# A two-layer perceiver: second cross-attention's outputs on 32-column strips, first cross-attention's normalisation on ScalarE

## The chip, the cores and the metric

The kernel runs as one program on one NeuronCore of a Trainium2 chip. A core has TensorE (PE in the profile; PEld are its weight loads), VectorE (DVE), ScalarE (ACT), GpSimd (POOL) and SyncE (SP, which starts the transfers here). Each engine works through its own queue in order, and semaphores order the engines among each other. The metric is the device time of one execution in microseconds (us); less is better.

## The reference

The input `x` has 32 batches of 32 latents of 512 numbers, the context `ctx_768` has 32 batches of 257 rows of 384. Six sublayers follow each other, each on the layer norm of `x` and added to `x`: a cross-attention to the context, a self-attention and a small expert layer, then a second cross-attention, a polynomial attention and a layer of eight experts. The change lies in the two cross-attentions. Cut to what matters:

```python
# first cross-attention: 8 heads of 64, keys from the context and from the latents
xn = layernorm(x, ln_x_g, ln_x_b)                  # x is the context here
kv = concatenate([xn @ Wkv.T, ln @ Wlkv.T], axis=1)
qn, kn = rmsnorm(q, qn_g) * SCALE, rmsnorm(k, kn_g)
attn = softmax(where(mask, einsum('bhid,bhjd->bhij', qn, kn), lowest))
out = einsum('bhij,bhjd->bhid', attn, v) @ Wo.T + bo

# second cross-attention: 16 heads of 32, keys from the context alone
q, k, v = x @ Wq + bq, y @ Wk + bk, y @ Wv + bv    # y is the context
weights = softmax(einsum('bhqd,bhkd->bhqk', q, k) * 32 ** -0.5)
out = einsum('bhqk,bhkd->bhqd', weights, v) @ Wo + bo
```

## The kernel before

`perceiver` runs six stages one after the other with a barrier between them: `latents`, `cross0`, `middle`, `cross1`, `poly`, `experts`. Numbers that enter a product are split into a high and a low half-precision part, and a product is three matmuls (`product`, L102 to L108: high by high, high by low, low by high). The order of work is written by hand: each engine has its own list of steps, and semaphores named by strings join them. Nothing is planned at run time in the two stages of the change.

**First cross-attention, `cross0` (L601 to L1148).** All engines run over `STEPS`, from -2 to 38, and in a step s each does pieces of several batches, since the work on a batch is spread over steps. For batch b VectorE takes statistics of the 256 context rows as two halves of 128 (`stats`, L738, in step b-2): BN_STATS, BN_AGGR and the addition of EPS, each once for a half. GpSimd raises the variance to the power -1/2 (`power`, L696, at the head of step b-1, with one instruction for a half). VectorE normalises the two halves (`norm`, L750, at the head of step b-1; the two instructions of L757), reading the context from `cx` and writing `y`. ScalarE and GpSimd make of `y` the split rows `yb` (`rows_high`, L899; `rows_low`, L706), TensorE turns `y` (`turn_context`, L999), ScalarE scales and shifts it (`affine`, L884), and from it come the keys. The sums of squares of the keys (`squares`, L760) go to GpSimd (`rms`, L711: L713 and the power L715, once for each half), and VectorE scales the keys with them (`key_scale`, L764). Scores, maximum (`softmax_max`), exponentials on ScalarE (`exps`, L918), scaling (`softmax_scale`, L784), and the turned probabilities follow. GpSimd's order in a step is `power`, `rows_low`, `rms` of half 0, `context_low`, `gather_keys`, `rms` of half 1. ScalarE's begins with `exps` and ends with `mix_high` of half 1. SP loads the context of batch b when `norm` of batch b-2 is done (L653).

**Second cross-attention, `cross1` (L1682 to L2016).** `walk` runs a `body` for each of the 32 batches. In body b TensorE computes the scores of batch b-1, the keys of batch b, the values of the first 128 context rows, turns the probabilities of batch b-1, computes the values of the other 128 rows, and then the outputs of batch b-1. VectorE takes the maximum, converts the next context (`high`), scales (`softmax_scale`, L1813), makes the low parts of keys (`key_low`, L1792), values (`value_low`) and probabilities (`probs_low`, L1821, and L1823 for the 257th row), in every other batch a split of weights for the next stage (`next_low`, L1829), and last `out_sum`. GpSimd copies a key column, makes the low part of the next context (`low`, L1756) and the low part of the outputs (`out_low`).

`outputs` (L1985) holds four heads in a product: the weights are 128 columns of values, the moving operand the probabilities of four heads, 128 columns, and of the 128 x 128 result only four 32 x 32 blocks on the diagonal are wanted. This is done for four groups of heads (k), two halves of rows (i) and the three split parts: 24 matmuls, and four more for the 257th row. `out_sum` then gathers the diagonal blocks and adds the bias, with one instruction for each of the four blocks (L1836):

```python
for k in range(CK):
    fs = slice(k * P, (k + 1) * P)
    for i in range(2):
        cs = slice(i * P + k * S, i * P + (k + 1) * S)
        product(pe, by_head(k), (vb[u][:, i, 0, fs], vb[u][:, i, 1, fs]), hl(PT, slice(0, G), cs), k == 0 and i == 0, False, True)
```

In the later stage `poly`, `attend` (L2413) uses products whose weights are 32 columns wide and whose results lie in one of four strips of 32 partitions.

## Time and profile before

| | us |
|---|---|
| median of three runs | 1756.78 |
| the three runs | 1763.71, 1755.2, 1756.78 |
| the profiled execution | 1754.3 |
| its span in the trace | 1752.5 |

| engine | busy us | share of the span |
|---|---|---|
| PE | 1522.9 | 87% |
| PEld | 1063.3 | 61% |
| DVE | 1238.2 | 71% |
| ACT | 905.8 | 52% |
| POOL | 678.2 | 39% |

The sums in this document are made against the profiled execution, 1754.3 us. The busy shares are averages over six stages; for a change in two of them the stretches of these two are read. In a timeline a row has the start in us, the length from the first start to the last end of the instructions merged in it, engine, line, operation, tile written and tiles read, shape, and their count; in brackets stand the engine's idle time before it and what ended that. Matmuls overlap, so that one lasts longer than the step from one to the next. In TensorE's rows 128*32 is the weights' shape and 128x128 behind it the moving operand's.

### The profile page before, as it was taken

Reading aid. Unit: us, or ns where it says so; the run is one execution under the profiler, and the core shown is the slowest. Engines: PE = TensorE matmul, PEld = TensorE weight load, DVE = VectorE, ACT = ScalarE, POOL = GpSimd, SP = SyncE. Lnnn points to the kernel's source line nnn. Section 1 sums busy time; section 2 is a strip of 40 time slices with the busy share of each in tenths; the row PEclk is TensorE's granted clock in tenths of the full one; section 3 lists DMA queues with packets and bytes.
Section 4 is the critical chain, followed back from the end, with each engine's and each line's share of the span. In section 5 each row is a group of like instructions: output and inputs, shape, how many; then the busy total and the mean of one; then the engine's idle time right before and its main releaser. Section 6 shows DMA issues by size and latency. Waiting matters only on the chain. (4 is left out here: it accounts for less than half of the span.)

```text
span 1752.5 us, 44762 instructions
## 1 busy us (share of the span) xinstructions
PE 1522.9 (87%) x17727; PEld 1063.3 (61%) x17727; DVE 1238.2 (71%) x2855; ACT 905.8 (52%) x1954; POOL 678.2 (39%) x792
## 2 busy tenths in 40 slices
PE   6967999999947997799999999699992699989997
PEld 3534666666635775567766776345551578778876
DVE  7858989998846887588888888377775754454441
ACT  5546777777633443355555555133333465555552
POOL 4547777777610210212211211245552323323332
PEclk9979999999979998899999999799995799999999
DMA  6121111111140000022211110300001775565512
GB/s 231 42 64 32 34 47 47 47 47 47 35 175 1 2 2 1 31 86 86 70 57 38 39 31 18 152 1 14 14 14 66 244 218 146 149 183 158 135 33 71
DMA packets 51301, 127.43 MB, mean 73 GB/s; under 512 B 8144, under 2 KB 20784, under 8 KB 51041
## 3 DMA queue, kind: packets, MB, share of 16 engines
q1 hardware_dynamic: 46066, 112.64, 19.7%
q0 software_dynamic: 5008, 11.64, 3.4%
q8 instruction: 157, 2.57, 0.6%
q14 instruction: 70, 0.57, 0.1%
HBM read 110.83 MB, written 15.68 MB: 72 GB/s over the span
## 5 line engine op out<-in xcount | busy, mean ns | idle before, releaser
L106 PE MATMUL e_pGU<-XT,WB 128*128 128x128 f16 x1344 | 232.3, 222 | 14.2 <-issue 9.0
L108 PE MATMUL e_pGU<-XT,WB 128*128 128x128 f16 x1344 | 232.2, 222 | 4.3 <-issue 4.2
L107 PE MATMUL e_pGU<-XT,WB 128*128 128x128 f16 x1344 | 232.2, 222 | 0.0
L2613 DVE SCALAR_TENSOR_TENSOR WB<-raw,WB 128x1024 f16<-128x1024 f32 x96 | 116.2, 1231 | 79.7 <-ACT WB L2764 79.7
L106 PEld LDWEIGHTS e_pGU<-XT,WB 128*128 128x128 f16 x1344 | 133.6, 99 | 21.2 <-issue 18.8
L108 PEld LDWEIGHTS e_pGU<-XT,WB 128*128 128x128 f16 x1344 | 133.7, 99 | 3.2 <-issue 3.2
L107 PEld LDWEIGHTS e_pGU<-XT,WB 128*128 128x128 f16 x1344 | 133.6, 99 | 1.5
L1767 POOL TENSOR_TENSOR XT<-dzo,XT 128x128 f16<-128x128 f32 x32 | 13.7, 428 | 282.8 <-ACT XT L1912 282.8
L2594 POOL TENSOR_TENSOR XT<-e_mf,XT 128x256 f16<-128x256 f32 x84 | 59.1, 704 | 165.4 <-ACT XT L2778 165.4
L715 POOL TENSOR_TENSOR crn<-css,mhalf 128x8 f32<-128x8 f32 x64 | 112.0, 1750 | 5.3
L2764 ACT ACTIVATE WB<-raw 128x1024 f16<-128x1024 f32 x96 | 97.9, 1044 | 14.7 <-PE e_pY L108 13.7
L2731 DVE SCALAR_TENSOR_TENSOR e_mf<-e_pGU,e_sg 128x256 f32<-128x256 f32 x84 | 35.4, 421 | 84.1 <-ACT e_sg L2776 80.4
L1895 ACT ACTIVATE dpr<-dpS,dnm 128x257 f32<-128x257 f32 x128 | 59.1, 474 | 35.3 <-DVE dnm L1805 35.3
L106 PE MATMUL cpP<-cPT,raw 128*128 128x128 f16 x384 | 69.1, 222 | 8.1 <-DVE raw L810 2.3
L106 PE MATMUL cpK<-W,cLT 128*128 128x512 f16 x192 | 74.3, 387 | 1.0 <-POOL cLT L704 1.0
L107 PE MATMUL cpK<-W,cLT 128*128 128x512 f16 x192 | 73.8, 384 | 0.0
L108 PE MATMUL cpK<-W,cLT 128*128 128x512 f16 x192 | 73.8, 384 | 0.0
L923 ACT ACTIVATE probs<-cpS,cnm 128x289 f32<-128x289 f32 x64 | 31.6, 499 | 78.3 <-DVE cnm L782 78.3
L2778 ACT ACTIVATE XT<-e_mf 128x256 f16<-128x256 f32 x84 | 35.0, 417 | 70.8 <-DVE e_mf L2731 70.8
L108 PE MATMUL cpP<-cPT,raw 128*128 128x128 f16 x384 | 68.4, 220 | 0.0
L107 PE MATMUL cpP<-cPT,raw 128*128 128x128 f16 x384 | 68.4, 220 | 0.0
L2776 ACT ACTIVATE e_sg<-e_pGU 128x256 f32<-128x256 f32 x84 | 31.8, 378 | 63.1 <-PE e_pGU L108 62.4
(571 smaller groups left out, 5500.9 us busy)
## 6 DMA issues: line engine op xcount, KB each, us to landing
raw<-in_WE SPq DMA_DIRECT2D x96, 512.0 KB, 5.8
raw<-in_W SPq DMA_DIRECT2D x37, 512.0 KB, 4.6
ctxin<-in_ctx SPq DMA_DIRECT2D x32, 384.0 KB, 3.5
ctxin<-in_ctxT SPq DMA_DIRECT2D x32, 384.0 KB
cv<-vlat SPq DMA_DIRECT2D x32, 96.0 KB
X<-in_x SPq DMA_DIRECT2D x8, 256.0 KB, 8.5
vlat<-vl SPq DMA_DIRECT2D x8, 256.0 KB, 2.0
dv<-vrem SPq DMA_DIRECT2D x128, 0.8 KB
```

What stands on the lines that cost most here:

```text
L106: pe.matmul(out, lh, rh, start=first, stop=False, skip_group_check=shared)
L107: pe.matmul(out, lh, rl, start=False, stop=False, skip_group_check=shared)
L108: return pe.matmul(out, ll, rh, start=False, stop=last, skip_group_check=shared)
L715: pool.tensor_tensor(rn[i][:, :], ss[i][:, :], mhalf[:, 0:H0], ALU.pow).then_inc(sig[f"c0_rn{i}"], 1)
L923: act.activation(pr[:, g, :], pS[:, g, 0:KEYS], ACT.Exp, bias=nm[:, g:g + 1], scale=1.0, accum_out=rsum[:, g:g + 1]).then_inc(sig["c0_exp" ...
L1895: act.activation(pr[:, g, :], pS[:, g, 0:SC], ACT.Exp, bias=nm[:, g:g + 1], scale=SCALE, accum_out=rsum[:, g:g + 1]).then_inc(sig["d_exp"], 1)
L2594: pool.tensor_tensor(mT[:, 1, 2 * g:2 * g + 2, :], mf[g % 2][:, :].rearrange("p (a n) -> p a n", a=2), mT[:, 0, 2 * g:2 * g + 2, :], ALU.s ...
L2613: dve.scalar_tensor_tensor(WB[w][:, 1, a], ring[n][:, :], WS, WB[w][:, 0, a], ALU.mult, ALU.subtract)\
L2731: dve.scalar_tensor_tensor(mf[g % 2][:, :], pGU[g % 2][:, 2 * T:4 * T], 1.0 / WS, sg[g % 2][:, :], ALU.mult, ALU.mult)\
L2764: act.activation(WB[w][:, 0, a], ring[n][:, :], ACT.Copy, scale=WS).then_inc(sig["e_whi"], 1)
L2776: act.activation(sg[g % 2][:, :], pGU[g % 2][:, 0:2 * T], ACT.Silu, scale=1.0 / WS).then_inc(sig["e_sg"], 1)
L2778: act.activation(mT[:, 0, 2 * g:2 * g + 2, :], mf[g % 2][:, :].rearrange("p (a n) -> p a n", a=2), ACT.Copy)\
```

## The change

In `cross1`, `outputs` makes a matmul for each single head: weights of 32 columns, 32 moving columns, and a result in one of four strips of 32 partitions, so that all results together fill one 128 x 128 block (`pOut`). There are 96 of these and 16 for the 257th row. The first 96 wait for the probabilities alone, the last 16 for the tail's low part as well. `out_sum` is one addition over 128 partitions. `low` on GpSimd gets a wait for the scalings of the batch in work (`d_pr`).

In `cross0`, `norm` moves from VectorE to ScalarE, as `Identity` with scale and bias at the head of ScalarE's step; GpSimd's `power` takes one power for both halves and then makes the bias, -mean times the power, with one instruction for each half; it stands at the end of a step for the batch after the next, where it stood at the head of the following step. The statistics of both halves lie in one tile, and EPS is added once. `stats` waits for the `power` of the batch before, and `power` for the `norm` of the batch before, as the tiles are shared.

```diff
@@ -638,8 +638,7 @@
         block = c.enter_context(nc.Block())
-        (st0, mv0, rs0), (st1, mv1, rs1) = st["work"]
-        bn, mv, rs = (st0, st1), (mv0, mv1), (rs0, rs1)
+        bn, mv, rs = sb(c, "cbn", [P, 2, 6]), sb(c, "cmv", [P, 2, 4]), sb(c, "crs", [P, 2, 2])
         maskrow = st["maskrow"]
@@ -694,9 +693,13 @@
             def power(b):
+                pool.wait_ge(sig["c0_stat"], 5 * b + 5)
+                if b:
+                    pool.wait_ge(sig["c0_norm"], 2 * b)
+                pool.tensor_tensor(rs[:, :, 0:1], mv[:, :, 2:3], mhalf[:, 0:2].unsqueeze(2), ALU.pow).then_inc(sig["c0_pow"], 1)
+                pool.wait_ge(sig["c0_pow"], b + 1)
                 for i in range(2):
-                    pool.wait_ge(sig["c0_stat"], 6 * b + 5 + i)
-                    pool.tensor_tensor(rs[i][:, :], mv[i][:, 2:3], mhalf[:, 0:1], ALU.pow).then_inc(sig["c0_rstd"], 1)
+                    pool.tensor_scalar(rs[:, i, 1:2], rs[:, i, 0:1], mv[:, i, 0:1], -1.0, ALU.mult, ALU.mult).then_inc(sig["c0_rstd"], 1)
@@ -722,8 +725,6 @@
             for s in STEPS:
-                if on(s + 1):
-                    power(s + 1)
                 if on(s - 1):
@@ -732,6 +733,8 @@
                     rms(s - 1, 1)
+                if on(s + 2):
+                    power(s + 2)
@@ -739,23 +742,14 @@
                 for i in range(2):
-                    dve.bn_stats(bn[i][:, :], cx[u][:, i, :]).then_inc(sig["c0_stat"], 1)
+                    dve.bn_stats(bn[:, i, :], cx[u][:, i, :]).then_inc(sig["c0_stat"], 1)
+                if b:
+                    dve.wait_ge(sig["c0_rstd"], 2 * b)
                 for i in range(2):
-                    dve.wait_ge(sig["c0_stat"], 6 * b + 1 + i)
-                    dve.bn_aggr(mv[i][:, 0:2], bn[i][:, :]).then_inc(sig["c0_stat"], 1)
-                for i in range(2):
-                    dve.wait_ge(sig["c0_stat"], 6 * b + 3 + i)
-                    dve.tensor_scalar(mv[i][:, 2:3], mv[i][:, 1:2], EPS, None, ALU.add).then_inc(sig["c0_stat"], 1)
-
-            def norm(b):
-                u = b % 2
-                if b >= 2:
-                    dve.wait_ge(sig["c0_T"], b - 1)
-                    dve.wait_ge(sig["c0_ylo"], b - 1)
-                for i in range(2):
-                    dve.wait_ge(sig["c0_rstd"], 2 * b + 1 + i)
-                    dve.tensor_scalar(y[u][:, i, :], cx[u][:, i, :], mv[i][:, 0:1], rs[i][:, 0:1], ALU.subtract, ALU.mult)\
-                       .then_inc(sig["c0_norm"], 1)
+                    dve.wait_ge(sig["c0_stat"], 5 * b + 1 + i)
+                    dve.bn_aggr(mv[:, i, 0:2], bn[:, i, :]).then_inc(sig["c0_stat"], 1)
+                dve.wait_ge(sig["c0_stat"], 5 * b + 4)
+                dve.tensor_scalar(mv[:, :, 2:3], mv[:, :, 1:2], EPS, None, ALU.add).then_inc(sig["c0_stat"], 1)
@@ -841,8 +835,6 @@
             for s in STEPS:
-                if on(s + 1):
-                    norm(s + 1)
                 if on(s - 7):
@@ -881,6 +873,16 @@
         def _(act):
+            def norm(b):
+                u = b % 2
+                act.wait_ge(sig["c0_rstd"], 2 * b + 2)
+                if b >= 2:
+                    act.wait_ge(sig["c0_T"], b - 1)
+                    act.wait_ge(sig["c0_ylo"], b - 1)
+                for i in range(2):
+                    act.activation(y[u][:, i, :], cx[u][:, i, :], ACT.Identity, bias=rs[:, i, 1:2], scale=rs[:, i, 0:1])\
+                       .then_inc(sig["c0_norm"], 1)
+
             def affine(b):
@@ -961,6 +963,8 @@
             for s in STEPS:
+                if on(s + 1):
+                    norm(s + 1)
                 if on(s - 2):
@@ -1709,7 +1713,7 @@
         hl = lambda t, *ix: (t[(slice(None), 0, *ix)], t[(slice(None), 1, *ix)])
-        by_head = lambda k: pO[:, k, :].rearrange("p (j q) -> p j q", j=BPT)
+        pOut = pO[:, 0, :].rearrange("p (k q) -> p k q", k=CK)
         W5, cols5 = st["W5"], st["W5cols"]
@@ -1753,6 +1757,8 @@
                 pool.wait_ge(sig["d_xhi"], b + 1)
+                if b >= 2:
+                    pool.wait_ge(sig["d_pr"], (G + 1) * (b - 1))
                 pool.tensor_tensor(LT[u][:, 1, :, :], xT[u][:, :, :], LT[u][:, 0, :, :], ALU.subtract).then_inc(sig["d_xlo"], 1)
@@ -1831,11 +1837,8 @@
                 dve.wait_ge(sig["d_olo"], b + STARTS["d_olo"])
-                for j in range(BPT):
-                    r = slice(j * S, (j + 1) * S)
-                    dve.tensor_tensor(zo[r, :, :], pO[r, :, r],
-                                      vecs[r, VAT["bv1"]:VAT["bv1"] + CK].unsqueeze(2).broadcast_to([S, CK, S]), ALU.add)\
-                       .then_inc(sig["d_z"], 1)
+                dve.tensor_tensor(zo[:, :, :], pOut, vecs[:, VAT["bv1"]:VAT["bv1"] + CK].unsqueeze(2).broadcast_to([P, CK, S]), ALU.add)\
+                   .then_inc(sig["d_z"], 1)
@@ -1907,7 +1910,7 @@
             def out_high(b):
-                act.wait_ge(sig["d_z"], BPT * b + BPT + STARTS["d_z"])
+                act.wait_ge(sig["d_z"], b + 1 + STARTS["d_z"])
                 sig.passed(act, "act")
@@ -1952,7 +1955,7 @@
                         pe.wait_ge(sig["d_vlo"], 2 * b - 1 + STARTS["d_vlo"])
-                        pe.wait_ge(sig["d_z"], BPT * b - BPT + STARTS["d_z"])
+                        pe.wait_ge(sig["d_z"], b - 1 + STARTS["d_z"])
                 else:
@@ -1985,15 +1988,20 @@
                 pe.wait_ge(sig[f"d_v3_{u}"], 32 * b + (64 - 32 * u))
+                pe.wait_ge(sig["d_ptlo"], 3 * b + 2)
+                for i in range(2):
+                    for n, (a, w) in enumerate(((0, 0), (0, 1), (1, 0))):
+                        for k in range(CK):
+                            for j in range(BPT):
+                                h = slice((k * BPT + j) * HD1, (k * BPT + j + 1) * HD1)
+                                pe.matmul(pOut[j * HD1:(j + 1) * HD1, k, :], vb[u][:, i, a, h], PT[:, w, j, i * P + k * S:i * P + (k + 1) * S],
+                                          start=i == 0 and n == 0 and k == 0, stop=False, skip_group_check=True)
                 pe.wait_ge(sig["d_ptlo"], 3 * b + 3)
                 for k in range(CK):
-                    fs = slice(k * P, (k + 1) * P)
-                    for i in range(2):
-                        cs = slice(i * P + k * S, i * P + (k + 1) * S)
-                        product(pe, by_head(k), (vb[u][:, i, 0, fs], vb[u][:, i, 1, fs]), hl(PT, slice(0, G), cs), k == 0 and i == 0, False, True)
-                for k in range(CK):
-                    m = pe.matmul(by_head(k), v3[u][:, k * P:(k + 1) * P], PTt[:, k * S:(k + 1) * S].unsqueeze(1).broadcast_to([3 * G, BPT, S]),
-                                  start=False, stop=k == CK - 1, skip_group_check=True)
+                    for j in range(BPT):
+                        h = slice((k * BPT + j) * HD1, (k * BPT + j + 1) * HD1)
+                        m = pe.matmul(pOut[j * HD1:(j + 1) * HD1, k, :], v3[u][:, h], PTt[:, k * S:(k + 1) * S],
+                                      start=False, stop=True, skip_group_check=True)
                 m.then_inc(sig["d_o"], 1)
@@ -2010,7 +2018,7 @@
                 turn_probs(B - 1)
-                pe.wait_ge(sig["d_z"], BPT * (B - 1) + STARTS["d_z"])
+                pe.wait_ge(sig["d_z"], B - 1 + STARTS["d_z"])
                 outputs(B - 1, (B - 1) % 2, 0)
```

## Rows read from the trace of the kernel before

**Rows 1.** Busy time: stretch, length, PE, PEld, DVE, ACT, POOL, PEclk, DMA share, GB/s
```profile
313.03:324.08 11.05, 10.48 (x132) 7.01 (x130) 10.06 (x26) 8.06 (x19) 8.79 (x10) 1.00 0.35 102
904.32:916.04 11.72, 11.36 (x139) 8.19 (x140) 10.45 (x24) 6.03 (x19) 2.23 (x3) 1.00 0.11 35
```

**Rows 2.** Timeline of TensorE, second cross-attention: start, length, line, tiles, count [idle <-releaser]
```profile
913.58 0.38 PE L106 MATMUL dpV<-W,KL 128*128 128x512 f16 x1
...
915.30 0.38 PE L108 MATMUL dpV<-W,KL 128*128 128x512 f16 x1
...
916.04 0.22 PE L106 MATMUL dpO<-dPT,dvb 128*128 128x128 f16 x1 [0.36 <-DVE dPTt L1823]
...
917.32 0.22 PE L108 MATMUL dpO<-dPT,dvb 128*128 128x128 f16 x1
...
917.47 0.39 PE L1995 MATMUL dpO<-dPTt,dv 12*128 12x128 f16 x4
...
917.79 0.71 PE L1971 MATMUL dpS<-dk,XT 32*32 32x257 f16 x48
```

**Rows 3.** Timeline of VectorE, second cross-attention
```profile
906.18 1.24 DVE L1836 TENSOR_TENSOR dzo<-dpO,vecs 32x128 f32<-32x128 f32 x4 [0.27 <-PE dpO L1995]
...
907.45 1.23 DVE L1803 TENSOR_REDUCE dmx<-dpS 128x4 f32<-128x1028 f32 x1
...
910.17 1.31 DVE L1813 TENSOR_SCALAR dpr<-dpr,drinv 128x256 f32<-128x256 f32 x2
...
911.60 0.62 DVE L1813 TENSOR_SCALAR dpr<-dpr,drinv 128x256 f32<-128x256 f32 x2
...
912.21 1.65 DVE L1792 SCALAR_TENSOR_TENSOR dk<-dpK,vecs,dk 128x256 f16<-128x256 f32 x4
...
914.37 1.28 DVE L1821 TENSOR_TENSOR dPT<-dpS,dPT 128x512 f16<-128x512 f32 x2
...
915.57 0.33 DVE L1823 SCALAR_TENSOR_TENSOR dPTt<-dPTt,dthird,dpS 12x128 f16<-12x128 f16 x1
```

**Rows 4.** Timeline of GpSimd, second cross-attention
```profile
909.43 1.64 POOL L1756 TENSOR_TENSOR dLT<-ctxin,dLT 128x768 f16<-128x768 f32 x1 [0.82 <-DVE dLT L1786]
```

**Rows 5.** Timeline of TensorE, `attend` of the stage `poly`
```profile
1236.66 0.26 PE L106 MATMUL pl_bO<-pl_pat,pl_v 128*32 128x128 f16 x4
...
1237.29 0.25 PE L108 MATMUL pl_bO<-pl_pat,pl_v 128*32 128x128 f16 x4
```

**Rows 6.** L1107 on TensorE: timeline, then its line view (ns min/median/max)
```profile
305.98 0.28 PE L1107 MATMUL cpO<-cPTt,cv 99*64 99x32 f16 x8
...
L1107 PE MATMUL cpO<-cPTt,cv x256: 177/183/234, 193.3 to 503.8; 99*64 99x32 f16 x128
```

**Rows 7.** Timeline of GpSimd, first cross-attention
```profile
313.36 1.67 POOL L715 TENSOR_TENSOR crn<-css,mhalf 128x8 f32<-128x8 f32 x1
...
315.00 1.07 POOL L699 TENSOR_TENSOR rs<-mv,mhalf 128x1 f32<-128x1 f32 x2
...
317.76 0.25 POOL L713 TENSOR_SCALAR css<-css 128x8 f32<-128x8 f32 x1
...
318.10 1.86 POOL L715 TENSOR_TENSOR crn<-css,mhalf 128x8 f32<-128x8 f32 x1
```

**Rows 8.** Timeline of VectorE, first cross-attention; last, line view of L776
```profile
317.96 0.86 DVE L757 TENSOR_SCALAR cy<-ctxin,mv,rs 128x384 f32<-128x384 f32 x2
...
319.99 0.69 DVE L768 SCALAR_TENSOR_TENSOR ckh<-cpK,crn 128x512 f32<-128x512 f32 x1 [0.44 <-POOL crn L715]
...
322.45 0.27 DVE L748 TENSOR_SCALAR mv<-mv 128x1 f32<-128x1 f32 x2
...
L776 DVE SCALAR_TENSOR_TENSOR khat<-cpKT,vecs,khat x64: 741/747/753, 130.6 to 483.2; 128x512 f16<-128x512 f32 x64
```

**Rows 9.** Timeline of ScalarE, first cross-attention
```profile
313.59 1.01 ACT L890 ACTIVATE cz<-cpT,vecs 128x256 f32<-128x256 f32 x2
...
321.38 0.51 ACT L923 ACTIVATE probs<-cpS,cnm 128x289 f32<-128x289 f32 x1 [2.43 <-DVE cnm L782]
```

## The prediction

> **What bounds the kernel now.** The change touches two stages of 32 batches each, the first and the second cross-attention, so I read these two: first the busy time in one period of each [rows 1], then TensorE's order of time around the outputs of the second [rows 2], what VectorE and GpSimd do in the same batch [rows 3, 4], and last the order of GpSimd, VectorE and ScalarE in the first [rows 7 to 9].
>
 The batch's predecessor starts its outputs at 904.32 (11.72 before the 916.04 of [rows 2]) and its scores 1.75 later, at 906.07; VectorE first makes the four additions of `out_sum` (906.18, 1.24 us) and takes the maximum only at 907.45, though scores end at 906.78; from there its queue runs on until L1823 ends at 915.90 [rows 3], and the next outputs start at 916.04. So the outputs' 1.75 us and the additions both lie on the path that sets the period. In that queue the first two scalings L1813 take 1.31 us and the next two 0.62, in the same shape; under the first two lies GpSimd's L1756, 909.43 to 911.07 [rows 3, 4]. One instruction is held there until the other engine is done.
>
> In the first cross-attention a period takes 11.05 us with TensorE busy for 10.48 [rows 1]. It isn't the bound: the loop goes through GpSimd and VectorE. GpSimd has no break from L715 of the keys' second half (313.36) over the two powers L699, `rows_low` L708 and L713 to the L715 of the next first half, which ends at 319.96 [rows 7]; VectorE has waited 0.44 us for just that and starts L768 at 319.99 [rows 8]; maximum, statistics, scaling and sums of squares follow and release GpSimd's next L713. L715 takes 1.67 us at 313.36 and 1.86 at 318.10; under the second lie VectorE's two normalisations L757, which the change takes away [rows 7, 8].
>
> **The change part by part.**
>
> *Outputs on strips.* Before: 24 products with 128 moving columns, 916.04 to 917.32 for 23 steps, 0.056 us each; 0.15 to the first tail product, 0.32 from there to the scores; 1.75 in all [rows 2]. After: 96 products with 32 columns, in 24 groups of four strips that write different partitions, and 16 tail products in four groups. Do four strips run side by side? `attend` of a later stage does this with 128x32 weights and 128 columns: twelve rows of four, 1236.66 to 1237.29 for eleven of them, 0.057 us for four products [rows 5]. What 32 columns save, L1107 shows: eight products with 32 columns on two strips, 0.28 us from the first start to the last end, of which one product is 0.18 [rows 6]; that leaves 0.10 for three steps of a strip, 0.032 each, weight loads included. The bounds for a group of four are therefore 0.032 (two strips, 32 columns) and 0.057 (four strips, 128 columns). I take 0.033: the step follows the number of columns in both, and L1107 has the change's. 24 x 0.033 = 0.79. Then one change of the array's shape: the old one took 0.15 where a step is 0.056, so 0.10 on top of a short step, 0.12. Tails 4 x 0.033 = 0.13; the scores use the same 32x32 cells, so no second change. Sum 1.04 against 1.75: 0.71 saved. With 0.057 it is 1.37 + 0.12 + 0.23 = 1.72, and nothing is saved here.
>
> *The earlier wait.* The first 96 products now wait for L1821, which ends at 915.65 (914.37 + 1.28), and only the tails for L1823 behind it [rows 3]. TensorE itself is ready after the last product of the values, 915.30, plus one step of 0.215 (913.58 to 915.30 is eight steps), plus 0.10 for the change of shape: 915.62 [rows 2]. The 0.74 from 915.30 to 916.04 become 0.32; 0.42 saved. If L1821 doesn't move, its end plus the 0.14 from L1823's end to the products (915.90, 916.04) is 915.79; then 0.17 of this is lost, 5 us over the stage.
>
> *One addition for four.* Four of 32x128 take 1.24 us, so one of 128x128, with the same elements in a partition, 0.31 [rows 3]. It comes between the outputs' end, 1.2 us after their start, and the scores' end (1.04 + 0.71 = 1.75 after it), and is hidden there. In every other batch a split of weights of 1024 elements stands ahead of it (an estimate from L1821, 0.64 for 512: 1.2 us); it pushes the maximum by 0.3 to 0.7, which the slack below takes.
>
> *The added wait on GpSimd.* `low(b+1)` now waits for the scalings of batch b-1, so L1756 moves from 909.43 to some 912.3 [rows 4]. Queued behind it are `out_low` and the next key's copy, needed after the next outputs, some 3 us later than it ends; TensorE needs its own result in the next batch's keys, and the load that it releases a batch after that. The scalings go from 1.31 to 0.62. L1756 then lies over the four `key_low` L1792 (912.21) [rows 3], which read one tensor in PSUM and one in SBUF. Bounds: nothing, or up to 1.64 if they are held as the scalings were. I take nothing: L776, the same operation on the same kinds of tensors in the first stage, takes 741 to 753 ns in all its 64 places [rows 8], while GpSimd is busy for 8.79 of 11.05 [rows 1].
>
> *Period of the second stage.* VectorE's loop: 1.79 to the maximum where it was 3.13, then 8.20 to the end of L1821, less 0.4 (the exponentials come later than the first scalings) to 0.69, plus 0.14: at most 9.7, or 10.4 behind a split. TensorE's own: 1.04 + (915.62 - 906.07) = 10.59. TensorE sets the end. 11.72 - 10.59 = 1.13; times 31 is 35 us.
>
> *Normalisation on ScalarE, merged statistics.* Off VectorE go two L757, 0.86 [rows 8], ahead of 0.44 of idle time, so they are worth nothing by themselves. What counts is L715 without them: 1.86 to 1.67, 0.19 on the loop. One addition of EPS for two: 0.27 [rows 8] to some 0.16, 0.1; no more, since the scaling behind it needs the exponentials too. On GpSimd two powers (1.07) become one (half of it, 0.55), a wait on itself as between L713 and L715 (0.09), and two small scalings as L713 (0.25 each) [rows 7]: 1.14, 0.07 more. Net 0.2 a batch; I count 27 batches, as fill and loads hold some: 5.5 us. On ScalarE two activations with scale and bias (two of 256 elements take 1.01; with 384 from SBUF 1.0 to 1.4) stand ahead of the exponentials, where it idles 2.43 us [rows 9]; that is their cover, and beyond it each batch would lose what sticks out. The waits that come with it are past when they are reached: ScalarE gets to the normalisation at 318.95 (321.38 less 2.43), when `rows_low`, which it waits for and which ends ahead of L713 at 317.76, is done [rows 7, 9]; `power`, ahead of `rows_low` in GpSimd's queue, waits for a normalisation 5 us old, and `stats`, ahead of the scaling on VectorE, for a `power` as old. TensorE turns the normalised context only behind the scores and nine key products, and SP's load that waits for the normalisation has most of a period in hand. Bounds: from 10 us gained (0.3 a batch) to 3 lost.
>
> **Sum.** 35 + 5.5 = 40.5 us off the profiled execution's 1754.3 (span 1752.5): 1714. The median of the three runs is 1756.8, 0.14% higher; I leave it at 1714.
>
> **The rivals.**
>
> *The strips stay at 0.057 a group*, because something other than columns limits four strips. What is saved is the wait and 0.03, 0.45 a batch, 14, and 5.5: 1735. For it: L1107 has two strips only. Against: the scores get 48 products with smaller cells into 0.71 us, their last one's length included [rows 2].
>
> *The strips take turns*, the slower side. All four use all rows of the array; if a strip could load weights only while the others are still, each of 112 products would take its own 0.032: 3.58 + 0.12 against 1.75, a period of 13.25, 1.53 x 31 = 47 slower, 5.5 back: 1796. It decides from 0.020 us a product on, where outputs of 2.35 us eat all gains. Against it stand [rows 5]: 0.014 a product. The Trainium skill, "TensorE: Matmul & The Clock Gate", in Part 3's section "The mechanism", lets a weight load overlap running matmuls only where the row group differs; by that rule the time is this rival's, and [rows 5], four strips with the same rows, disagree with it.
>
> *VectorE is held after all*: the four `key_low` lose 1.64 to L1756 in its new place. VectorE's loop is then 1.79 + 8.20 - 0.69 + 1.64 + 0.14 = 11.1, with the splits 11.3 on average; 0.4 x 31 = 13 and 5.5: 1735.
>
> *The first stage pays for ScalarE*: if 0.5 us a batch stick out ahead of the exponentials, 15 us lost there: 1754 - 35 + 15 = 1734.
>
> **How the numbers follow.** Forecast, 1703 to 1726: 0.69; strips at 0.057: 0.11; VectorE held: 0.06; first stage pays: 0.05; strips take turns: 0.05; no change to speak of, gains and losses even: 0.04. The range reaches from 1703 (groups at 0.026, 1.33 a batch, 41, and 10 in the first stage) to 1737, which takes in the rivals around 1735. A measurement of this kernel can tell 0.5%, 8.8 us, from no change; faster 0.91, within 0.04, slower 0.05.
>
> **What would show it.** Right: groups of four outputs about 0.03 apart; no wait ahead of them; a period of 10.6 in the second stage; all scalings L1813 near 0.35; every L715 near 1.67 and a period of 10.85 in the first stage. Wrong: groups 0.056 or single products 0.03 apart; TensorE waiting for L1821 by more than 0.2; `key_low` above 0.5; exponentials that start behind the normalisation instead of behind the maximum.

## The result and the profile after

The changed kernel takes 1748.17 us (median of 6 runs), the kernel before 1756.35 in the same runs: a ratio of 0.9951, with a 95% interval of 0.9936 to 0.9967. So 8 us are gained where 40 were forecast, and the time lies outside the range. The profiled execution of after took 1747.29 us.

Where it went is seen stage by stage. From the first to the last maximum of the second cross-attention (31 periods) it was 363.57 us before and is 359.94 now: 3.6 us gained, not 35. A period of the first was 11.06 us and is 11.08. Some 3 us more of the 7 between the two profiled executions lie behind that last maximum (657.4 us before, 654.4 now), almost all of it work that the change leaves alone; the same stretch is 659.2 in e1's execution (below), so nothing is credited for it.

The second stage isn't slow throughout. The starts of its maxima (L1809) lie 12.36, 10.49, 11.0, 10.53, 12.39, 10.5, 10.73, 10.45 and 12.35 us apart, and so on: undisturbed batches take 10.45 to 10.59, which is what was forecast, but 14 of the 31, at first every fourth and later two or three of four, take 12.0 to 14.1. The timeline of TensorE in one of the long ones (start, length, line, tiles, count, idle time before and its releaser; weight loads left out):

```profile
738.81 0.38 PE L108 MATMUL dpV<-W,dLT 128*128 128x512 f16 x1
739.12 0.93 PE L1997 MATMUL dpO<-dPT,dvb 128*32 128x32 f16 x96
739.98 0.27 PE L2003 MATMUL dpO<-dPTt,dv 12*32 12x32 f16 x16
740.12 0.63 PE L1974 MATMUL dpS<-dk,XT 32*32 32x257 f16 x39
742.90 0.31 PE L1974 MATMUL dpS<-dk,XT 32*32 32x257 f16 x9 [2.16 <-issue]
```

Values to outputs 0.31, outputs 0.86, tails 0.14: all as forecast. Then, after 39 of the 48 products of the scores, nothing for 2.16 us. The releaser is "issue": no semaphore, no other engine. The waits of TensorE over the whole stage of after (line waited at, releaser, us in total, times, longest):

```profile
PE dpS L1974 <- issue: 20.2, 10, 2.4
PE dpK L107 <- issue: 2.0, 2, 1.6
PE dpK L108 <- issue: 1.3, 1, 1.3
PE dpK L106 <- issue: 1.0, 2, 0.8
```

That makes 24.5 us in all. In the kernel before, TensorE's one wait in this stage was the known one for L1823 [rows 2]; there was none of this kind:

```profile
PE dpO L106 <- DVE dPTt L1823: 11.2, 30, 0.7
```

The DMA traffic of the moment of the stop, 738 to 744 us in 40 slices (share of the DMA engines, GB/s, queues), shows what arrives then:

```profile
DMA  0000000000000000030000000000000000000000
GB/s 0 0 0 0 0 0 0 0 0 0 0 0 0 0 0 0 0 109 0 0 0 0 0 0 0 5 0 0 0 0 5 0 0 0 0 5 0 0 0 0
q8 instruction: 1, 0.02, 1.0%
```

One packet of the queue "instruction", of 16 KB, which starts in the slice 740.55 to 740.70. Over the whole execution the queue has (packets, MB, share) in before and in after:

```profile
q8 instruction: 157, 2.57, 0.6%
...
q8 instruction: 178, 2.92, 0.7%
```

And the places where TensorE stops have a pattern. Number all its rows in the trace from the start, weight loads, matmuls and its sequencer's own rows (the waits for semaphores among them) together: the stops stand at 14017, 15809, 17601, 19393, 19905, 21185 and so on, always a multiple of 256 apart. So TensorE's program comes in blocks of 256 instructions, one packet each; the count agrees, as after has 5376 rows more than before (41890 and 36514), 21 x 256, and 21 packets more. Each body of the stage now has 450 such rows: 112 products of the outputs make 224 with their weight loads, the 48 of the scores 96, and these 320 pass in some 1.6 us. The boundary of the blocks wanders through the bodies. For twelve of the batches of after, worked out from these rows: where the outputs start, how many instructions later a block begins, how long TensorE takes to use it up, and the distance between two instructions at its end, in us.

```
outputs at  block begins after  used up in  distance at its end
739.12      46                  1.20        2.43
752.05      108                 3.41        0.47
762.92      170                 7.62        0.00
773.58      232                 9.64        0.00
784.10      38                  1.19        1.87
796.44      100                 3.04        0.24
828.17      30                  1.09        1.91
840.49      92                  2.61        0.68
885.32      84                  2.20        1.06
917.84      14                  1.08        2.57
932.46      76                  1.80        1.54
979.80      68                  1.40        1.90
```

TensorE stops at 16 boundaries of this stage (the shortest stop, 0.24, isn't among the 15 waits above). From the entry into a block to the first instruction of the next one it takes 3.0 to 3.9 us at 15 of them, whether the block was used up in 1.1 us or in 3.4; at the 16th, which ends at 1066.80, it takes 4.8, and there the packet too comes a microsecond later than elsewhere. A block that lasts longer than this costs nothing. In the kernel before no 256 rows in a row of this stage passed in less than 8.7 us.

The two stretches that answer to [rows 1] are here a period of the first stage and the whole second one (stretch, length, then PE, PEld, DVE, ACT, POOL busy, PEclk, DMA share, GB/s):

```profile
313.46:324.54 11.08, 10.38 (x131) 6.88 (x129) 9.38 (x22) 9.21 (x21) 8.54 (x12) 1.00 0.34 101
...
731.00:1090.90 359.90, 335.30 (x6908) 239.78 (x6905) 265.75 (x636) 201.28 (x573) 66.94 (x90) 0.98 0.18 53
```

In the second, TensorE is idle for 24.6 us of 359.9, and its granted clock is 0.98. VectorE was freed as planned, in both: 9.38 of 11.08 where it was 10.06 of 11.05, and 265.75 of 359.90 where it was 310.59 of 363.57. In the first stage GpSimd's chain shows why nothing came out (timeline of GpSimd, after):

```profile
311.50 0.25 POOL L716 TENSOR_SCALAR css<-css 128x8 f32<-128x8 f32 x1 [2.03 <-DVE css L756]
311.83 1.65 POOL L718 TENSOR_TENSOR crn<-css,mhalf 128x8 f32<-128x8 f32 x1
313.46 0.69 POOL L699 TENSOR_TENSOR crs<-cmv,mhalf 128x2 f32<-128x2 f32 x1
314.25 0.50 POOL L702 TENSOR_SCALAR crs<-crs,cmv 128x1 f32<-128x1 f32 x2
314.71 1.64 POOL L711 TENSOR_TENSOR raw<-cy,raw 128x768 f16<-128x768 f32 x1
316.44 0.25 POOL L716 TENSOR_SCALAR css<-css 128x8 f32<-128x8 f32 x1
316.77 1.66 POOL L718 TENSOR_TENSOR crn<-css,mhalf 128x8 f32<-128x8 f32 x1
```

The second L718 is at 1.66 where it was 1.86 [rows 7], as forecast. But from the end of the first to `rows_low` it is now 313.46 to 314.71, 1.25, where it was 1.03 (from 315.00 [rows 7] to this row of before):

```profile
316.03 1.64 POOL L708 TENSOR_TENSOR raw<-cy,raw 128x768 f16<-128x768 f32 x1
```

### The profile page after: what moved, and what is told of

The parts are those of the page before. It is cut to its first block and busy times, and to the rows that moved or that the text cites. A ratio compares the mean times of both kernels' runs of the same rounds, so it can differ in the third digit from the quotient of the medians.

```text
span 1745.3 us, 50134 instructions
## 1 busy us (share of the span) xinstructions
PE 1502.1 (86%) x20415; PEld 1046.4 (60%) x20415; DVE 1166.5 (67%) x2663; ACT 944.7 (54%) x2018; POOL 675.2 (39%) x824
## 5 line engine op out<-in xcount | busy, mean ns | idle before, releaser
L718 POOL TENSOR_TENSOR crn<-css,mhalf 128x8 f32<-128x8 f32 x64 | 105.8, 1654 | 5.3
L1798 DVE SCALAR_TENSOR_TENSOR dk<-dpK,vecs,dk 128x256 f16<-128x256 f32 x128 | 53.8, 477 | 14.9 <-ACT dk L1887 14.7
```

The source lines that it names most:

```text
L718: pool.tensor_tensor(rn[i][:, :], ss[i][:, :], mhalf[:, 0:H0], ALU.pow).then_inc(sig[f"c0_rn{i}"], 1)
L1798: dve.scalar_tensor_tensor(khat[u][:, 1, m, 0:FULL], pK[m // 2][:, (m % 2) * FULL:(m % 2 + 1) * FULL], vecs16[:, VAT["bk1"] + m:VAT["bk1"] ...
```

## The experiments

The theory: TensorE runs out of instructions when a block of 256 is used up in less than the 3.3 us or so in which the next one comes. Rivals: the strips disturb the scores behind them by themselves; or it is the larger amount of instructions.

**One part alone.** The kernel before with the change of one stage.

> The kernel before with the second cross-attention's part of the change alone (strips, one addition, the earlier wait). Theory (fetch): TensorE now uses up a block of 256 instructions faster than the next one is there, whenever the burst of outputs and scores falls across a block's boundary; this belongs to the second stage alone. So about 1748 us, as the whole change (1745 to 1752), second-stage periods of 10.5 with one of 12.4 or so among three or four. Rival (spread): the 8 us gained come from both stages, and the stalls of the second stage from what the first stage's new code does to the stream: about 1752 or above, or other stalls.

Measured: 1752.79 us, ratio 0.997 (0.9957 to 0.9984). The stops stand at the same instruction numbers (14017, 15809, 17601, 19393 ...), so they belong to the second stage's code alone; its 31 periods took 357.68 us. The median lies 0.8 us above the theory's range and inside the rival's, but its ratio is not apart from that of the whole change (0.9936 to 0.9967), so the total decides nothing. What its profiled execution (1755.3, the longest of its nine) has over after, 8.2 us, lies outside the periods of both stages: 3.2 us ahead of the first maximum of the first, 2.6 between the two (249.0 from its last maximum to the first of the second, 246.4 in after) and 4.8 behind the second; the second stage itself is 2.3 shorter. Other kernels show these 249.0 as well (e3, e7, e10), with the same work there; why some executions are longer in it stays open.

> The kernel before with the first cross-attention's part alone (normalisation on ScalarE, merged statistics). Theory: the 0.19 us that one inverse root saves a batch goes to the two longer operations and the two small products on GpSimd, so the period stays at 11.06 to 11.10 and the time at 1756 (1753 to 1759). The prediction's own sum for this part was 5.5 us, so 1751. Rival: ScalarE's two normalisations push the exponentials, 1760 or more.

Measured: 1754.96, ratio 0.9991 (0.9979 to 1.0003), period 11.09: the first stage's part is worth nothing that can be measured.

**Moving the boundary.** Body of 512 instructions, so that the boundary stands still, once late in the burst of outputs and scores (e3: a block begins 178 instructions behind the outputs' start and lasts 4.3 us), once early in it (e4: 20 behind it, 1.08 us). The edit in `keys`, and how e4 differs:

```diff
+SPLITS = lambda b: 31                          # e3
+SPLITS = lambda b: (0, 13)[b] if b < 2 else 31 # e4
+def halved(b, place, out, left, right, first, last):
+    for n, (w, x) in enumerate(((left[0], right[0]), (left[0], right[1]), (left[1], right[0]))):
+        ...
+        if 3 * place + n >= CK * XK * 3 - SPLITS(b):
+            pe.matmul(out[:, 0:P], w, x[:, 0:P], start=begin, stop=end, ...)
+            i = pe.matmul(out[:, P:FULL], w, x[:, P:FULL], start=False, stop=end, ...)
```

> The changed kernel; of the 36 products of 128x256 for the keys in the second cross-attention, 31 are issued as two halves of 128 columns, with the same result, so that a body has 512 TensorE instructions (a whole number of blocks of 256) and the boundary stays at the same place, late in the outputs and scores. Theory (fetch): the stalls of about 2 us are gone in every batch, all periods 10.5 to 10.8 (the 31 extra instructions are outside the dense burst), so 1748 - 9 stalls x 2 to 3 us - later ones = 1715 to 1725. Rival (strips): the strips themselves hold up the scores behind them; then the stalls stay and the time is 1748 or more. Rival (amount): more instructions in all take longer to come; then every batch gets longer, 1755 or more.

Measured: 1717.77, ratio 0.9775 (0.9754 to 0.9795). Every period but the first (10.05) lies between 10.5 and 10.7; the 31 took 328.88 us, 34.7 less than before. TensorE's timeline, and the engines' busy time in a long stretch of the stage:

```profile
909.58 0.38 PE L108 MATMUL dpV<-W,dLT 128*128 128x512 f16 x1
909.89 0.93 PE L2009 MATMUL dpO<-dPT,dvb 128*32 128x32 f16 x96
910.75 0.27 PE L2015 MATMUL dpO<-dPTt,dv 12*32 12x32 f16 x16
910.87 0.70 PE L1986 MATMUL dpS<-dk,XT 32*32 32x257 f16 x48
...
740.00:1050.00 310.00, 310.00 (x7521) 236.24 (x7506) 249.45 (x597) 190.71 (x539) 64.88 (x87) 1.00 0.21 61
```

No stop is left in 310 us. The strips are the same, so they don't hold the scores up; and this kernel has more instructions than after (185 packets against 178), so it isn't the amount.

> As e3, with 18 fewer halvings in one body and 31 fewer in another at the start, so that the boundary of the blocks lies some 158 instructions earlier in each body: about 20 instructions into the outputs. Hardly any more or fewer instructions than e3. Theory (fetch): now every batch stalls by about 2 us in the scores, periods 12.3 to 12.8, so 31 x 2 = 62 us above e3: about 1780 (1765 to 1795). Rival (strips) and rival (amount): the same time as e3 within 3 us, since the instructions are the same.

Measured: 1808.35, ratio 1.0298 (1.027 to 1.0325): 91 us between two kernels that differ by 31 + 18 halved products in two of 32 batches. The sign and the place are the theory's, the size is half as large again. Waits of TensorE, one stop, and two stretches behind a stop:

```profile
PE dpS L1986 <- issue: 58.3, 31, 2.3
...
945.88 0.43 PE L1986 MATMUL dpS<-dk,XT 32*32 32x257 f16 x26
948.53 0.51 PE L1986 MATMUL dpS<-dk,XT 32*32 32x257 f16 x22 [2.21 <-issue]
...
948.50:952.00 3.50, 3.47 (x46) 2.88 (x47) 2.23 (x5) 1.45 (x7) 0.00 (x0) 0.53 0.37 115
962.60:966.10 3.50, 3.50 (x75) 3.27 (x76) 2.36 (x6) 1.59 (x7) 0.00 (x0) 1.00 0.39 115
```

31 batches, 31 stops. The eighth number of a stretch is the granted clock: behind this stop of 2.21 us it was 0.53 for 3.5 us, near the lower level, 1.2 GHz; behind the one that ended at 962.55 it stayed at 1.00. The length of a stop alone doesn't tell which: behind the distance of 1.89 us that ended at 825.64 the clock fell as well, behind that of 2.50 at 840.20 it didn't. Over the whole stage, 420.62 us, it was 0.92 on average, where it was 1.00 in e3. So the difference of 91.7 us in this stage (420.62 - 328.88) is 58.3 of stops and about 8% of 420.62, some 33, of clock: 91 to 92. In after the same sum is 24.5 and 2% of 359.9, some 7: 31.5, against 31.1 between after and e3. (The shares are rounded, which is worth 2 us either way; that the sums meet so closely is partly luck.)

**The terms of the second stage, on top of e3.** Where nothing stops, the prediction's smaller terms can be read. The times of e3, e5, e6, e7 and e9 overlap in their intervals, so these are read from the period of each profiled execution. e8 and e12 (below), whose second stage is e3's, have 10.62 and 10.61 there against its 10.61: differences of 0.02 or so mean nothing, larger ones are read.

```diff
-pe.wait_ge(sig["d_ptlo"], 3 * b + 2)   # e5, e9, e11: ahead of the 96 products
+pe.wait_ge(sig["d_ptlo"], 3 * b + 3)
-if b >= 2:                             # e7, e9, e11: in GpSimd's low
-    pool.wait_ge(sig["d_pr"], (G + 1) * (b - 1))
-dve.tensor_tensor(zo[:, :, :], pOut, ...)             # e6, e11: in out_sum
+for j in range(BPT):
+    r = slice(j * S, (j + 1) * S)
+    i = dve.tensor_tensor(zo[r, :, :], pOut[r, :, :], ...)
```

> As e3, with the one earlier wait undone: the outputs wait for the low parts of everything, the rest columns too, before their first product. In e3 these low parts end at 909.83 us and the outputs' first product starts at 909.89, behind the values' products. Theory: the wait is met before TensorE comes to it, so it is worth 0 to 0.1 us a batch and the time is e3's, 1716 to 1721. Rival (the prediction's own sum): 0.42 us a batch, 31 batches, so 13 us above e3: about 1731.

Measured: 1723.75, 0.9806 (0.9779 to 0.9834), period 10.75 against 10.61: 0.14 a batch, a little more than the theory's and a third of the rival's. The rest's low part ends at 906.20 in this trace and the outputs start at 906.34 (the 0.14 from L1823's end in the kernel before [rows 2, 3]), while the values' last product at 905.95 would have let them start at 906.26:

```profile
905.87 0.33 DVE L1829 SCALAR_TENSOR_TENSOR dPTt<-dPTt,dthird,dpS 12x128 f16<-12x128 f16 x1
...
906.34 0.92 PE L2009 MATMUL dpO<-dPT,dvb 128*32 128x32 f16 x96
```

> As e3, with the outputs' addition again as four, one on each strip of 32 partitions. Theory (and the prediction): VectorE's longer addition (some 0.3 us a batch) is hidden, since TensorE is busy 21.30 of 21.30 us in two batches of e3: 1716 to 1721. Rival: the maximum waits behind the additions, and the softmax behind the maximum, so 0.3 us a batch reach the period: 1727.

Measured: 1719.18, 0.9785 (0.9769 to 0.9801), 10.67 a period. The four take 1.18 us where the one takes 0.27, so 0.9 longer and not 0.3, and 0.06 of that reaches the period. Hidden but for that, as the prediction had it:

```profile
912.63 1.18 DVE L1842 TENSOR_TENSOR dzo<-dpO,vecs 32x128 f32<-32x128 f32 x4
```

> As e3, without the new wait of GpSimd's low half (it may start with VectorE's scalings again, as in the kernel before). Theory: the scalings beside it take 1.31 instead of 0.62 us, the probabilities' low parts end 0.69 later, at 910.25 instead of 909.56, while TensorE comes to the outputs at 909.89: 0.36 us of wait a batch, 11 us in all, about 1729. If so, the 0.42 us of the prediction came from this move and not from the earlier wait. Rival: VectorE has room for it, 1716 to 1721.

Measured: 1719.34, 0.9784 (0.9768 to 0.98), period 10.59. My theory fell. The scalings are held again, but VectorE makes it up a little later, since it then waits 0.26 instead of 0.78 us for ScalarE's values:

```profile
906.98 1.32 DVE L1817 TENSOR_SCALAR dpr<-dpr,drinv 128x256 f32<-128x256 f32 x2
...
910.94 0.69 DVE L1802 SCALAR_TENSOR_TENSOR dvb<-dpO,dvb 128x512 f16<-128x512 f32 x1 [0.26 <-ACT dvb L1890]
```

> As e3, with both waits as in the kernel before: the outputs wait for the rest columns' low part, and GpSimd's low half doesn't wait for the scalings. Theory: each of the two is enough to free most of the 0.42 us; with the scalings at 1.31 again VectorE still ends the rest's low part within 0.1 us of TensorE's arrival, since it then waits less for ScalarE's values: e5 plus 0 to 0.1 us a batch, 1722 to 1727. Rival (the prediction's sum): the 0.42 us of the kernel before are back, 13 us above e3, 1731.

Measured: 1721.74, 0.9806 (0.9782 to 0.983), period 10.72: 0.11 above e3 and no more than e5. The rival is refuted: with both waits undone TensorE waited for L1827 once in the stage, 0.3 us. So the one addition for four is enough to clear the gap.

> As e9 (both waits undone), with four additions too: of the second stage's part only the strips are left. Theory: each of the three other edits frees VectorE enough for the outputs' wait to be met; with none of them the 0.4 to 0.5 us of the kernel before (e10: 11.73 to 11.21) are back: period 11.0 to 11.15, 1729 to 1734. Rival: the strips alone end the outputs so much earlier that VectorE is ahead anyway; then the time is e9's, 1720 to 1726.

Measured: 1734.83, 0.9885 (0.9862 to 0.9908), period 11.15. With all three undone the wait of the kernel before is back (waits of TensorE over the stage):

```profile
PE dpO L2009 <- DVE dPTt L1827: 14.7, 30, 0.7
```

So the strips alone bring 11.73 to 11.15, 0.58. On top of them the one addition by itself brings 0.43 (e9), the two waits together 0.48 (e6), all three 0.54 (e3). Neither wait was run alone with the strips.

> The kernel before with the two waits of the second stage alone: GpSimd's low half behind the scalings, and the outputs' main products without a wait for the rest columns' low part. Outputs of whole width and four additions stay, and so does the order of the products. Theory (and the prediction): 0.42 us a batch, period 11.3 instead of 11.73, about 1743, with no stall, as 112 outputs' products of 0.055 us use a block up in over 4 us. Then the strips give the remaining 0.7. Rival: without the strips the wait only moves, 1753 to 1757.

```diff
# the kernel before
+pool.wait_ge(sig["d_pr"], (G + 1) * (b - 1))   # in low, from b = 2 on
-pe.wait_ge(sig["d_ptlo"], 3 * b + 3)
+pe.wait_ge(sig["d_ptlo"], 3 * b + 2)           # and 3 * b + 3 ahead of the tails
```

Measured: 1741.39, 0.9908 (0.9885 to 0.993), period 11.21, no stop: 0.52 a batch. (The 112 of the expectation is the number of the strips' products; of whole width there are 28.) Strips 0.58 and waits 0.52 make 1.10; e6, which has just these two, has 1.06 (11.73 to 10.67), and e3 with the one addition 1.12: the two parts nearly add up. These two waits by themselves, in the old form of the products, gain 16 us, more than the whole change does.

**The first stage: what its part is worth.** The theory of the trace is that GpSimd's chain from L716 to L718 and VectorE's from L762 to L756 make the period, with the new 1.25 us of roots and small products inside.

```diff
# e8: e3, and in GpSimd's loop of the first stage
+if on(s + 2):
+    power(s + 2)
 if on(s - 1):
     rms(s - 1, 1)
-if on(s + 2):
-    power(s + 2)
# e12: the same place for the roots, but the first stage otherwise as in the kernel before
```

> As e3, and in the first cross-attention GpSimd's roots for the normalisation are moved ahead of the second root of the keys, into the 2.0 us in which GpSimd waits for VectorE's sums (the statistics are there 1.4 us before these sums). Theory: GpSimd's chain from the sums to VectorE's scaling of the keys (two roots of 1.66, the low half of 1.64 and this 1.25) sets the period of the first stage; without the 1.25 it falls from 11.09 to about 10.4, as in the last batches, which have no such roots: 0.67 times 28 batches is 19 us, so 1699 (1690 to 1708). Rival: another engine's order sets it, and the period stays: 1716 to 1721.

Measured: 1704.63, 0.9707 (0.969 to 0.9724), period 10.58 instead of 11.09. GpSimd's timeline:

```profile
305.11 0.69 POOL L699 TENSOR_TENSOR crs<-cmv,mhalf 128x2 f32<-128x2 f32 x1 [1.39 <-DVE cmv L752]
305.91 0.50 POOL L702 TENSOR_SCALAR crs<-crs,cmv 128x1 f32<-128x1 f32 x2
306.50 0.25 POOL L716 TENSOR_SCALAR css<-css 128x8 f32<-128x8 f32 x1
306.83 1.66 POOL L718 TENSOR_TENSOR crn<-css,mhalf 128x8 f32<-128x8 f32 x1
308.46 1.65 POOL L711 TENSOR_TENSOR raw<-cy,raw 128x768 f16<-128x768 f32 x1
```

The roots now stand in GpSimd's idle time, and `rows_low` follows L718 at once. 0.51 a batch, short of the 0.67 expected (the time is inside the range): TensorE is now busy for 10.45 of 10.58 us (297.94 to 308.52), where it was 10.38 of 11.08 in after. This is the fastest kernel of the study, 3% below the kernel before.

> The second stage as in e3; the first stage as in the kernel before, with the normalisation on VectorE and two sets of statistics, but the roots moved ahead of the second root of the keys as in e8. Against e8 this tells what the normalisation on ScalarE is worth once GpSimd no longer holds the period. Theory: nothing, since VectorE waits 0.80 us for ScalarE's mix at the place where the normalisation of 0.86 stood: period 10.6 to 10.7, 1703 to 1709. Rival: VectorE is the bound there now, and its 0.86 and the 0.1 of the statistics come on top: 11.0 to 11.5, 1717 to 1730.

Measured: 1712.64, 0.9754 (0.9737 to 0.9771), period 10.51. In the period the theory holds, and more: with the normalisation on VectorE it is 0.07 shorter than in e8. VectorE's timeline shows the 0.86 in the place of the wait for ScalarE's mix:

```profile
304.82 0.75 DVE L778 SCALAR_TENSOR_TENSOR khat<-cpKT,vecs,khat 128x512 f16<-128x512 f32 x1
305.48 0.86 DVE L759 TENSOR_SCALAR cy<-ctxin,mv,rs 128x384 f32<-128x384 f32 x2
306.25 0.28 DVE L819 SCALAR_TENSOR_TENSOR XT<-cpO,XT 128x128 f16<-128x128 f32 x1
306.49 0.56 DVE L812 TENSOR_TENSOR raw<-cpP,raw 128x384 f16<-128x384 f32 x1
```

The total is above the theory's range, though, and 8 us above e8's, on another chip. The profiled executions, 1705.61 and 1703.28, are 2.3 apart, and the first two batches of the stage, 12.19 each where e8 has 10.3, take 3.7 more; what the other runs of e12 lose (1711.7 to 1713.6) no trace shows. The ratios' intervals don't touch (0.969 to 0.9724 for e8), so e12, with the normalisation on VectorE and two sets of statistics, is 0.5% slower over the whole program, and why stays open. What can be said is that in the steady period the place of the roots gives the gain, with the normalisation on either engine; whether its move is worth something elsewhere isn't settled.

## Why the prediction was wrong, step by step

*Outputs on strips.* Right, in the mechanism and in the sizes. From the first product's start to the 96th's it is 0.74 us, 0.032 for a group of four (0.033 taken, from [rows 6]; bounds 0.032 and 0.057), then 0.11 to the tails (0.12 taken); outputs to scores 0.98 in e3, where 1.04 was forecast. The rivals of 0.057 a group and of strips that take turns are refuted: 96 products in 0.86 us, 0.009 each. The rule of the Trainium skill that was set beside the latter ("TensorE: Matmul & The Clock Gate", Part 3, "The mechanism") doesn't describe this trace any more than it did [rows 5]. (The same section of the Trainium skill names a load into a background weight buffer as a second case that goes ahead of running products; these traces don't show whether that is what happens.)

*The earlier wait.* The time from the values' last product to the outputs is 0.31, forecast 0.32. Its 0.42 was right as a gap, but it isn't the price of this wait: on top of the rest of the change it is worth 0.14 (e5), since two other edits clear the same gap.

*One addition, and GpSimd's new wait.* One addition takes 0.27 (0.31 forecast) and is hidden; even four are, but for 0.06 (e6). The scalings take 0.62 for two throughout the stage in after and e3, and the four `key_low` 1.65 as before, with GpSimd's L1762 beside them: not held, so that rival is refuted too. The loss of 0.17 a batch that the prediction kept open, should VectorE not come earlier, isn't there either: with the scalings held again the period stays (e7).

*Period of the second stage.* 10.59 forecast; 10.45 to 10.59 in the undisturbed batches of after, 10.61 in e3, whose halved products take some of it. TensorE sets the end, as forecast: 310.00 of 310.00 us busy in e3.

*Times 31.* This is the step that failed. 1.13 x 31 = 35 took it that TensorE has its next instruction at hand whenever its data are there. In after TensorE stops for want of it at 16 block boundaries: 24.5 us of stops and some 7 of lowered clock are what lies between 3.6 and 35. With the stops gone by halving some products, and nothing else changed, the stage gives 34.7. The page of before had the row that could have raised the question: its queue "instruction", 157 packets in 2.57 MB, 16 KB each. But no stop in that kernel's second stage showed a price, and the fourfold number of TensorE's instructions in the outputs (24 + 4 products became 96 + 16, with a weight load each) was costed at the array alone. The Trainium skill, "Runtime: NRT & Kernel Launch", section "Instruction fetch mechanics", has the 256 instructions a block and says that the next one is fetched while the current one runs, and that crossing a boundary is mostly hidden; the traces agree with the size, and with the second only as long as a block lasts 3 to 4 us.

*The first stage.* The smaller failure: the 5.5 us of this term aren't there. Forecast 0.2 a batch, measured -0.02. L718 gained its 0.19. The root of two columns was put at 0.55, half of 1.07; it takes 0.69. With the wait behind it and the small products, 0.50, GpSimd's part grew by 0.22 and not 0.07. The 0.1 of the merged addition of EPS didn't come: from the maximum to the reciprocal it was 2.00 (309.54 to 311.54) and is 2.01 (307.99 to 310.00), and the one addition starts 0.33 us after the first aggregate does (309.59, 309.92), where the first of two started after 0.22 (311.13, 311.35). That the normalisation on ScalarE is hidden was right; ScalarE still idles 1.26 us ahead of the exponentials.

## What to carry to other kernels

Cutting a matrix product into many small ones shortens the array's time, but count the instructions too: where a burst of them uses up a block of 256 in less than it takes to bring the next (3 to 4 us here), TensorE stops, and a stop can lower its clock on top. A body whose instructions are a multiple of 256, with the boundary where the block that follows lasts longer than that (e3: late in the burst, 4.3 us), avoids it; the same body with the boundary early in the burst (e4) stops in every batch. A wait named "issue" at places that are multiples of 256 instructions apart is how it is recognised. And a gap that two edits close is not the sum of two prices: undo each on top of the others before crediting it. Where an engine's chain set the period here, moving a step into that engine's idle time (e8, 0.51 us a batch) was worth more than taking work off another engine (nothing in the period).

## What the runs showed of the hardware

- TensorE's instructions came in packets of 16 KB, one for 256 instructions. At 15 of the 16 stops of after and the 31 of e4, the next block's first instruction ran 3.0 to 3.9 us after the entry into the block before it, at the 16th 4.8. Why it takes that long, no run here shows.
- By the trace's DMA records the packet itself started 0.7 to 1.4 us after that entry (at the 16th stop 2.1), and the first instruction ran 2.2 to 2.9 us after the packet's start, at all 47 (e4: entry at 944.96, packet at 946.22, next instruction at 948.53). That looks like no more than one block brought ahead at a time.
- Behind distances of 2.48 us (at 948.53 in e4), 2.57, 2.27 and 2.32 (at 921.54, 968.87 and 1018.27 in after) between two of TensorE's instructions the granted clock was 0.53, 0.64, 0.70 and 0.54 over the next 3.5 us; behind 2.63, 2.43, 2.38 and 2.33 (at 1066.80, 742.90, 1080.00 and 1032.84 in after) it stayed at 1.00. So the length of a stop doesn't decide it by itself.
- Four strips of 32 columns with the same 128 rows ran 96 products with 32 moving columns, each with a weight load of its own, in 0.86 us up to the tails' first; the groups of four started mostly 25 ns apart at first and 33 to 36 later.
- On GpSimd a root of 128x2 took 0.69 us, of 128x1 some 0.53, of 128x8 1.66, and a small product of 128x1 0.25.
